# Issuing the shifted read of a relative-position score one step later behind its write

## What was changed

The shifted read of a unit is issued two steps behind its writes, in place of one. Content products, transposes and exponentials, values and the copy of the heads are each one step later. The rows of k are loaded in the step behind, so that their distance to the content products stays 3 steps. The row sums of a batch are picked and inverted one step later, and in the draining body too. Buffers keep their sizes.

```diff
--- before.py
+++ after.py
@@ -29,7 +29,7 @@
 LOWEST = -3.0e38
 
 
-LAG_SCORE, LAG_EXP, LAG_PV, LAG_OUT = 3, 4, 5, 7
+LAG_READ, LAG_SCORE, LAG_EXP, LAG_PV, LAG_OUT = 2, 4, 5, 6, 8
 
 
 
@@ -45,7 +45,7 @@
 
 BANK_USES = [(1, "start", "tern", "gamma"), (4, "start", "tern", "fc_t"), (5, "start", "tern", "proj_t"),
              (1, "start", "vals", "v"), (3, "start", "tail", "h0"), (4, "start", "tail", "h1"),
-             (5, "start", "tail", "h2"), (6, "start", "tail", "h3"), (6, "end", "post", "sums"), (7, "start", "tail", "proj"),
+             (5, "start", "tail", "h2"), (6, "start", "tail", "h3"), (7, "start", "tail", "proj"), (7, "end", "post", "sums"),
              (8, "start", "prep", "xn_t"), (9, "start", "prep", "q"), (10, "start", "post", "heads"),
              (10, "end", "post", "attn_out"),
              (11, "start", "prep", "k"), (12, "start", "post", "x2_t"), (13, "start", "post", "fc0"),
@@ -370,10 +370,13 @@
 
             def load_k(b, k):
 
+                n = unit(b, k, 1)
+                if n is None:
+                    return
+                b, k = n // H, n % H
                 slot = k % RING
                 if k == 0:
                     sp.wait_ge(k_stored, b * 32 + 32)
-                n = b * H + k
                 if not (isinstance(n, int) and n < RING):
                     sp.wait_ge(content_done, (n - RING + 1) * T)
                 for part in range(2):
@@ -402,7 +405,7 @@
 
             def body(b):
                 for k, o in steps(b):
-                    n, m = unit(b, k), unit(b, k, 1)
+                    n, m = unit(b, k), unit(b, k, LAG_READ)
                     for t in range(0, T, 2):
                         if n is not None:
                             slot = k % RING
@@ -412,9 +415,9 @@
                             sp.dma_start(raw_dram[slot].rearrange("(p t m) -> p t m", p=P, m=ROW)[:, t:t + 2, :],
                                          raw[:, k % 2, t:t + 2, :]).then_inc(raw_written[slot], 16)
                         if m is not None:
-                            slot = (k - 1) % RING
+                            slot = (k - LAG_READ) % RING
                             if t == 0:
-                                sp.wait_ge(raw_written[slot], turn(b, k, 1) * 32 + 32)
+                                sp.wait_ge(raw_written[slot], turn(b, k, LAG_READ) * 32 + 32)
                                 if m >= RING:
                                     sp.wait_ge(turned, (m - (RING - 1)) * T)
                             sp.dma_start(score[:, slot, t:t + 2, :],
@@ -426,7 +429,7 @@
                             load_q(b, k + 2)
                         elif k + 2 == H and has_prep(b):
                             load_q(b + 1, 0)
-                        load_k(b, k)
+                    load_k(b, k)
 
                     if has_prep(b) and k == 0:
                         load_x(b + 1)
@@ -887,7 +890,7 @@
                     fc_copy(b, f"fc{k - 13}")
                 if has_tail(b) and k == 0:
                     fc_copy(b - 1, "fc3")
-                if has_post(b) and k == 7 and not draining(b):
+                if has_post(b) and k == 8 and not draining(b):
                     take_sums(b)
 
             def in_middle(b, k):
@@ -908,7 +911,7 @@
                         ternary_copy("fc_t", fc_w[:])
                     if k == 5:
                         ternary_copy("proj_t", proj_w[:].rearrange("p c d -> p (c d)"))
-                if draining(b) and k == 6:
+                if draining(b) and k == 7:
                     take_sums(b)
                     for t in range(T):
                         invert_sums(b, t)
@@ -934,8 +937,8 @@
                     if k == 7:
                         prep_norm(b + 1)
                 if has_post(b):
-                    if not draining(b) and k in (7, 8, 9):
-                        for t in ((0,), (1, 2), (3,))[k - 7]:
+                    if not draining(b) and k in (8, 9):
+                        for t in ((0, 1), (2, 3))[k - 8]:
                             invert_sums(b, t)
                     if k == 10:
                         residual(b)
```

## The program it belongs to

```python
xn = layernorm(_layernorm(x)) * gamma + beta
q, k, val = (heads of xn @ W + b)
p = (pe @ Wpos).reshape(s, H, HD)
AC = jnp.einsum('bihd,bjhd->bhij', q + u, k)
BD = jnp.einsum('bihd,jhd->bhij', q + v, p)
BD = _relative_shift(BD)      # a zero column in front, 512 x 513 read again as rows of 512
attn = jax.nn.softmax((AC + BD) / math.sqrt(d), axis=-1)
out = jnp.einsum('bhij,bjhd->bihd', attn, val).reshape(b, s, d) @ Wf + bf
x = x + out
h = gelu(_layernorm(x) @ ternary(W_fc).T)
x = x + (layernorm(h) * ln_w + ln_b) @ ternary(W_proj).T
```

## Baseline

| | us |
|---|---|
| median of 3 runs | 1024.32 (1023.91 to 1024.83) |
| profiled execution | 1025.52, span 1023.4 |
| TensorE matmul busy | 839.5 (82%) |
| VectorE busy | 723.0 (71%) |
| ScalarE busy | 656.5 (64%) |
| main DMA queue, packets' time on 16 engines | 91.4% of the span, 314.96 MB |
| SyncE's wait for the raw write, whole span | 149.1 in 97 waits |
| SyncE's wait for the copies of the raw scores, line 411 | 152.7 in 90 waits |

### Profiler output for the unedited kernel

One profiled execution on the slowest core, in us unless ns is written; L12 is line 12 of the kernel. 1 busy time (PEld: TensorE's weight loads), 2 busy tenths in 40 slices (PEclk: granted clock), 3 DMA queues, 4 the chain that ended last, 5 costly groups with the idle time before them and its releaser, 6 DMA issues.

```text
span 1023.4 us, 15785 instructions
## 1 busy us (share of the span) xinstructions
PE 839.5 (82%) x4844; PEld 535.5 (52%) x4844; DVE 723.0 (71%) x2101; ACT 656.5 (64%) x1166; POOL 131.0 (13%) x355
## 2 busy tenths in 40 slices
PE   2477877888888978889799887988889888998866
PEld 0354544555555555655465555655456555565535
DVE  5276756777777768778677768678588777787834
ACT  3356755676777667667676757667676766766543
POOL 5101000230111101220011301211012201101000
PEclk9779989999999999999999989999899998999979
DMA  6799999999999999999999999999999999999700
GB/s 122 253 349 333 349 359 323 341 337 355 335 321 348 334 351 331 336 303 357 334 330 320 340 357 309 340 318 339 322 330 326 322 353 317 337 339 348 240 0 21
DMA packets 107459, 316.63 MB, mean 309 GB/s; under 512 B 17776, under 2 KB 19440, under 8 KB 107376
## 3 DMA queue, kind: packets, MB, share of 16 engines
q1 hardware_dynamic: 104400, 314.96, 91.4%
q10 hardware_dynamic: 2976, 0.66, 0.3%
HBM read 165.88 MB, written 149.68 MB: 308 GB/s over the span
## 4 chain that ended last, share of the span: by engine, by line
DMA 38%; PE 33%; ACT 11%; DVE 9%; SPq 5%; issue 3%; POOL 0%; DVEq 0%; ACTq 0%; POOLq 0%
DMA raw<-raw 28%; PE act_ps L1131 9%; DMA q_rows<-q_split 9%; PE pv_ps L1149 6%; PE act_ps L1103 5%; PE ac_ps L1115 4%; ACT raw L600 4%; PE aux_ps L1034 3%; ACT prob_t L608 3%; SPq L420 2%; PE aux_ps L1022 2%; DVE stats L718 2%; SPq L368 1%; DVE score L811 1%; ACT hid L637 1%
## 5 line engine op out<-in xcount | busy, mean ns | idle before, releaser
L608 ACT ACTIVATE prob_t<-act_ps 128x512 f32<-128x512 f32 x512 | 287.5, 605 | 163.5 <-PE act_ps L1131 156.6
L600 ACT ACTIVATE raw<-act_ps 128x512 f32<-128x512 f32 x512 | 271.3, 609 | 154.6 <-PE act_ps L1103 147.9
L811 DVE TENSOR_SCALAR score<-score,row_max 128x512 f32<-128x512 f32 x512 | 242.2, 493 | 180.7 <-PE ac_ps L1115 121.2
L801 DVE CUSTOM_DVE_ANT_0 score<-ac_ps,score 128x512 f32<-128x512 f32 x512 | 340.9, 685 | 10.2 <-DMA score<-raw 10.2
L1131 PE MATMUL act_ps<-ident,score 128*128 128x128 f32 x2048 | 303.4, 283 | 52.8 <-DVE score L811 43.2
L1131 PEld LDWEIGHTS act_ps<-ident,score 128*128 128x128 f32 x2048 | 246.6, 145 | 159.2 <-issue 77.2
L1115 PE MATMUL ac_ps<-k_rows,q_rows 128*128 128x512 f32 x512 | 238.1, 496 | 18.4 <-DVE row_max L801 15.1
L1103 PE MATMUL act_ps<-pos_rows,q_rows 128*128 128x512 f32 x512 | 170.0, 435 | 49.7 <-DMA q_rows<-q_split 49.7
L1103 PEld LDWEIGHTS act_ps<-pos_rows,q_rows 128*128 128x128 f32 x512 | 94.7, 199 | 133.5 <-issue 61.0
L1149 PE MATMUL pv_ps<-prob_t,v_cols 128*32 128x512 f32 x1024 | 142.7, 633 | 0.8 <-ACT prob_t L608 0.8
L1115 PEld LDWEIGHTS ac_ps<-k_rows,q_rows 128*128 128x128 f32 x512 | 95.4, 197 | 51.9 <-DVE row_max L801 40.4
(11 more groups left out here) (117 smaller groups left out, 559.7 us busy)
## 6 DMA issues: line engine op xcount, KB each, us to landing
raw<-raw SPq DMA_DIRECT2D x256, 513.0 KB, 6.3
score<-raw SPq DMA_DIRECT2D x256, 512.0 KB, 6.5
q_rows<-q_split SPq DMA_DIRECT2D x128, 128.0 KB, 7.0
q_split<-split SPq DMA_DIRECT2D x32, 256.0 KB, 4.8
k_rows<-k_split SPq DMA_DIRECT2D x256, 32.0 KB, 5.7
k_split<-split SPq DMA_DIRECT2D x16, 256.0 KB, 5.4
x_prep<-L_attn_x SPq DMA_DIRECT2D x9, 256.0 KB, 5.7
x_post<-L_attn_x SPq DMA_DIRECT2D x7, 256.0 KB, 6.4
```

The costliest lines, as they stand in the source:

```text
L600: nc.scalar.activation(raw[:, k % 2, it, 1:ROW], act_ps[it][:], ACT.Copy).then_inc(raw_copied, 1)
L608: nc.scalar.activation(prob_t[:, prob_slot((k - LAG_EXP) % H), jt, :], act_ps[jt][:], ACT.Exp, scale=SCALE).then_inc(exp_done, 1)
L801: nc.vector.tensor_tensor_reduce(out=s, in0=ac_ps[it % 2][:], in1=s, scale=1.0, scalar=LOWEST, op0=ALU.add, op1=ALU.max, accum_out=row_max ...
L811: nc.vector.tensor_scalar(s, s, row_max[:, c:c + 1], None, ALU.subtract).then_inc(shifted_max, 1)
```

## Measured

New time over old: 0.9613, so faster.

The changed kernel took 985.73 us (median of 4 runs, 984.15 to 990.88), the kernel before 1024.57 us beside it (median of 4, 1023.91 to 1032.52). The ratio is 0.9613, with a 95% interval of 0.9554 to 0.9671. The profiled execution took 984.15 us, its span was 982.4 us (before 1023.4 us). I had forecast 1015 us, with 1003 to 1027 us as the range.

What follows compares the result with a forecast made beforehand. The prediction took the kernel's middle to be bound by its DMA engines. From 1024.3 us it took 7 us in the middle and 3 at the end, and added 1 for filling and draining: 1015 us, range 1003 to 1027 us.

Steps and rivals of the forecast that it cites:

- the wait would go: SyncE, middle: the change takes away its wait for the raw write's landing, 92.0 us in 65 waits between 214 and 900 us.
- the DMA engines were full, so that little could be won: Middle, 100 to 898 us: engines 98 to 100% busy at 327 to 343 GB/s; closing the whole gap would give 19 us.
- the third that I took: Middle: closing a good third of the gap to the 343 GB/s stretch over 684 us, about 7 us won.
- the waiting cost little because other halves were queued: Middle: little of SyncE's 92.0 us of waiting is idle time of the transfers, since other halves are queued meanwhile.
- the new steps would bring 1 us of filling and nothing else: Filling and draining: one more step gives back 1 us.
- TensorE's waits for q_rows may shrink: TensorE, middle: its waits for q_rows, 21.5 us, may shrink too; no separate gain was put in the sum.
- 3 us would be won at the end: End: statistics and hidden-layer norm on VectorE overlap the last transposes, exponentials and values, winning 3 of 5.4 us.

## Afterwards

### Why the prediction was wrong

The main cause of the measured outcome, 1024.57 to 985.73 us, is that SyncE no longer waits, ahead of each shifted read, for the write that it issued only one step earlier. With that wait put back alone in the changed kernel it took 1018.64 us (ratio 0.984 in place of 0.961). With the wait avoided in the kernel before and all stages at their old steps, it was 0.977. So the wait carries about 2.3 of the 3.9 points, and the other 1.6 come with the later steps of content products, exponentials and values. These shares are good to about a point, since the change and these runs were timed on different chips. Why the wait costs what it does inside the DMA engines stays open. Point by point:

- **That the wait would go: right.** 92.0 us of SyncE's waiting between 214 and 900 us went to nothing.
- **That the DMA engines were full, so that little could be won: wrong, and this is the step that failed.** I took the DMA share of 0.98 to 1.00 for a full queue and the best stretch, 343 GB/s, for the ceiling. That gave at most 19 us, of which I counted 7, with no row behind the third that I took. The changed kernel has the same share, 0.98 to 1.01, and moves 350.5 GB/s on average from 100 to 784 us where it moved 335.5, in one stretch 361. The last shifted read landed 47.5 us earlier. The share counts an open packet as busy however long it takes: packets of a shifted read took 207 ns on average before and 188 ns after, with a median of 159 ns in both. Had every packet taken the median of its size, 82.9% of the engines' time from 214 to 784 us would have been used before. The Trainium skill (DMA: Bandwidth & Descriptors, Specifications) puts the HBM limit per core at about 358 GB/s, half of what a stack gives to its two cores. The stretches before, 327 to 343 GB/s, lie 4 to 9% under that figure. The kernel runs on one core, and its stretch at 361 GB/s after the change lies slightly over it, so here the figure is no ceiling.
- **That the waiting cost little because other halves were queued: wrong.** With the steps left as they were and the reads turned to a buffer written a step earlier, so that there was nothing to wait for, the kernel took 1011.02 us (ratio 0.977). But it is not the waiting time as such. With both half writes ahead of the wait, SyncE waited 18.4 in place of 77.3 us (214 to 784 us) and the kernel took 1041.79 us, 0.75% more than before, with write packets at 186 ns in place of 170. There the reads also went out later, and the two effects were not parted.
- **That the new steps would bring 1 us of filling and nothing else: wrong.** Without SyncE's wait in either, and with the row sums taken late in both, the kernel with the old steps took 999.58 us and the one with the new ones 987.80 us on the same chip. At the old steps TensorE had 14 waits of over 2 us between 214 and 784 us and ran 35.8 us at the lower of its two clocks (1.2 GHz), at the new ones it had 1 such wait and 17.1 us. Splitting two of the long waits per batch, with no work left out, took the time at 1.2 GHz from 34.1 to 23.9 us and the median from 1003.54 to 999.75 us. Four executions of the changed kernel had mean clocks of 0.974 to 0.964 of full speed, and 0.010 of clock went with 5 to 7 us. The old and the new steps lie 0.010 apart, so an estimated 5 to 7 of the 11.8 us go with the clock; what the rest is was not isolated. The Trainium skill (TensorE: Matmul & The Clock Gate, Terms) takes the loss as the time at the reduced clock times one minus the clock's ratio, by which the 18.7 us less at 1.2 GHz are worth an estimated 9.4 us. The traces show less: two executions of the changed kernel, on two chips, differ by 13.7 us at 1.2 GHz, an estimated 6.9 us by that rule, and their batches by 0.5 us each, about 2.5 us over the same stretch. Gelu in the same step as the values is not the cause: with Gelu left out at both placements, the gap was 13.2 us (995.10 and 981.92 us).
- **That TensorE's waits for q_rows may shrink: no.** They were 21.5 us and are 20.3.
- **That 3 us would be won at the end: wrong in sign.** From the landing of the last shifted read to the end it took 55.0 us before and 61.5 after. The overlap that I counted on is there: from the last exponential to the pick of the row sums it takes 9.1 us, where it took 14.5. But the last exponentials end 21.0 us after the landing in place of 7.8. Of these 13.2 us more, 4.5 are Gelu with a table load before and behind it (1.28 + 1.91 + 1.28 us), which now comes ahead of them on ScalarE. In most of the other 8.7 us the chain runs through transposes, content products and values, of which the compute engines had more left when the transfers ended. Behind the pick of the row sums the changed kernel is 1.3 us shorter.

In the sum, I had -7 us in the middle, -3 at the end and +1 for a step more. The spans show -47.5 in the middle and +6.5 at the end. Two readings were off without bearing on this: the issue of a shifted read takes 0.34 us, not 0.33, and TensorE was busy for up to 99.5 of 114 us, not 99.

### What to carry to other kernels

A DMA share near 1.00 does not say that the transfers are at their limit: compare mean and median packet time, or the GB/s of the best stretch of any variant, before a gain is capped by it. A wait of the issuing engine for a transfer that it issued one step earlier can be worth moving a step away even if the queues look full; here it carried about 2.3 of 3.9%. Putting both writes ahead of that wait and of the reads was no substitute, it was 0.75% slower. When a stage of a software pipeline moves by a step, look at what it lands beside in every step of the period: TensorE's longest waits, and with them its clock, may matter more than the lag itself.

### What the runs showed of the hardware that was not expected

- The share of the DMA engines stayed at 0.98 to 1.01 while the rate lay anywhere from 316 GB/s (both writes ahead of the reads) to 361 GB/s (the change), per stretch of 114 us.
- Falls of TensorE's clock to 1.2 GHz often came within or right behind single waits of 2.6 to 2.7 us, at the same steps of batch after batch (2 and 10, in 7 of 10 cases with the old steps and the later row sums), and in step 15 at waits of 2.1 to 3.9 us. Some came behind less: waits of 1.8 us in the changed kernel, and pairs of 0.7 to 1.3 and 1.4 to 1.6 us where the long waits were split. The total of TensorE's gaps from 214 to 784 us differed little: 71.3 us at the old steps with 35.8 us at 1.2 GHz, and 63.7 us at the new ones with 17.1 us.
- The same kernel, timed on two chips, had ratios of 0.9703 and 0.9812 against the same kernel before, with intervals that don't meet. Differences under a per cent are to be read within one job.
